# Order of the last sums and stores: chunks 3 and 4 moved ahead of 1 and 2, and one more scaling moved to ScalarE

## The chip, the cores and the metric

The kernel runs on one core of one Trainium2 chip. The metric is the device time of one execution in microseconds, lower is better. Three runs of the kernel before gave 246.12, 246.58 and 247.54 us (median 246.58).

## The reference

The input is 16 images (3 x 224 x 224) and 128 text tokens of 128 features for each image. The steps are:

```
h = tokens of 28x28 patches (64 of them + 1 class token), times a position table
h = concat([h, txt])                     # 16 x 193 x 128
h = h + attention(layernorm(h))          # linear attention, 8 heads, plus a 3-tap convolution
x = layernorm(h)
shared = (silu(x @ sw1) * (x @ sw3)) @ sw2
top 2 of 8 experts by score + bias, p = sigmoid(scores), normalised to sum 1
out = h + sum_k p_k * expert_k(x) + shared
```

Every token thus gets three additions at the end: its first expert's row, its second expert's row, and the row of the shared block.

## The kernel before

The 3088 tokens are held as 25 tiles (`J`) of up to 128 rows in `hrow` (128 x 25 x 128): for each of 8 groups of two images (`G`) one tile of patches and two of text, and a last tile `CLS` of 16 class tokens. Tokens that go to an expert are written to `xs_dram` by expert, and the experts run over 56 tiles (`TILES`), in eight buffers, with one software pipeline over all engines. GpSimd scatters each finished tile to `y_dram`, which has one row for each token and each of its two experts (k = 0 and 1; k = 0 is the expert with the lower number, so its rows are complete earlier).

Behind the experts comes the tail, which the change is about. `CHUNKS` cuts the 25 tiles into five chunks: 0, 1, 2, 3 with six tiles each, and 4 with the class tile alone. `y_rows` receives the rows from `y_dram`, with a semaphore `y_loaded[k][c]` for each k and chunk.

Five instruction streams meet there, each with an order written out by hand:

- SyncE (`sync`, lines 436 to 455) loads the chunks of k = 0, then those of k = 1 (line 444, 384 KB for a chunk of six tiles, 8 KB for chunk 4). Then it stores finished chunks in the order `FINISHED` (line 451), each after `fin_done`. `out_views(c)` gives four stores for a chunk of six tiles (two text ones of 128 KB, two patch ones of 64 KB) and one for chunk 4. In the first turn SyncE issues all of them; from the second turn on it issues every other one, and ScalarE the rest (line 794).
- VectorE (`vector`, lines 1339 to 1360) adds: `add_results(c, k)` adds chunk c's rows of expert k to `hrow`. For chunks 0 to 2 the rows arrive already weighted, and one instruction does (line 1336). Tiles from `FROM` = 18 on (chunks 3 and 4) come unweighted and need the multiplication by `weight`: one instruction for each tile (line 1330), unless ScalarE has scaled them first.
- ScalarE (`scalar`, lines 778 to 794): `late_results` scales the six tiles of chunk 3 for k = 1 in place (line 782) behind the last `shared_silu`.
- The shared block goes over the tokens in nine parts (`SH`, 384 columns each, the last one with 16). Parts 0 to 6 (`EARLY` = 6) have their first half ahead of the experts; parts 7 and 8 lie in the tail. One part is: TensorE `shared_up(c, 0)` and `(c, 1)`, ScalarE `shared_silu` (line 675), VectorE `shared_mul` into `hidden_of(c, m)` (line 1157), TensorE `shared_down` (line 1586), VectorE `shared_add` into `hrow` (lines 1163, 1166). Below, "mul(8, 0)" is `shared_mul` of part 8, half 0, and the like.
- `hidden_of(c, m)` chooses the buffer of the product: `xrow[m]` for parts 6 and 8, `sh_h[m]` for the others. `shared_mul(c, 0)` waits with `after(dve, sh_down, ...)` until the `shared_down` that reads the same buffer is done.

TensorE's order in the tail is up(7, 0), down(6), up(7, 1), up(8, 0), up(8, 1), down(7), down(8); the change leaves it alone.

Of the kernel before, what the change touches and what calls it, by code (L numbers as in the profile page):

```python
# [10 lines left out]
ALU = mybir.AluOpType  # L11
ACT = mybir.ActivationFunctionType
# [21 lines left out]
CLS = J - 1  # L34
NID = J * P
EARLIER = G - 2
FROM = 3 * EARLIER
LATE = J - FROM
# [64 lines left out]
def build(nc, patches, txt, w_tok, cls, pos, wqk, bqk, small, gate_b,  # L103
# [4 lines left out]
    with ctx:  # L108
# [9 lines left out]
        def sems(name, n):  # L118
# [31 lines left out]
        hrow = sb("hrow", [P, J, D])  # L150
# [5 lines left out]
        xrow = [sb(f"xrow{i}", [P, 3, D]) for i in range(2)]  # L156
# [48 lines left out]
        weight = sb("weight", [P, 2, LATE])  # L205
# [14 lines left out]
        sh_h = [sb(f"sh_h{m}", [P, 3 * P]) for m in range(2)]  # L220
# [13 lines left out]
        y_rows = xd[:].rearrange("p j k r -> p (j k r)")[:, 0:2 * J * D].rearrange("p (k j d) -> p k j d", k=2, d=D)  # L234

        YC = 6
        CHUNKS = [(a, min(a + YC, J)) for a in range(0, J, YC)]
        FINISHED = (0, 1, 3, 2, 4)

        first_loaded, second_loaded = sems("first_loaded", len(FIRST)), sems("second_loaded", 2)  # L240
        s_cst, s_wtok, s_cls, s_pos, s_wqk, s_bq, s_cols, s_ids, s_wexp = (
# [33 lines left out]
        sh_up, sh_act, sh_mul, sh_down, sh_add = (  # L275
            sem(n) for n in ("sh_up", "sh_act", "sh_mul", "sh_down", "sh_add"))
# [6 lines left out]
        y_loaded = [sems(f"y_loaded{k}_", len(CHUNKS)) for k in range(2)]  # L283
        scaled, fin_first, fin_done, out_sent = sem("scaled"), sem("fin_first"), sem("fin_done"), sem("out_sent")
# [3 lines left out]
        def after(eng, s, value):  # L288

            if not isinstance(value, int) or value > 0:  # L290
                eng.wait_ge(s, value)
# [25 lines left out]
        EARLY = 6  # L317

        def hidden_of(c, m):
            return xrow[m][:].rearrange("p t d -> p (t d)") if c in (EARLY, EARLY + 2) else sh_h[m]  # L320

        def shared_cols(c):
            return (384 * c, 384) if c < G else (CLS * P, B)
# [17 lines left out]
        def out_views(c):  # L341

            a, b = CHUNKS[c]
            if a == CLS:
                return [(out.rearrange("(b s) d -> b s d", s=SEQ)[:, 0, :], hrow[0:B, CLS, :])]
            g0, g1 = a // 3, b // 3
            o = out.rearrange("(g b s) d -> s b g d", b=2, s=SEQ)
            h = hrow[:, a:b, :].rearrange("p (g t) d -> p t g d", t=3)
            views = [(o[1 + NP_:SEQ, i, g0:g1, :], h[:, 1 + i]) for i in range(2)]
            return views + [(o[1:1 + NP_, :, g, :], hrow[:, 3 * g, :]) for g in range(g0, g1)]  # L350

        @block.sync
        def _(sp):
# [19 lines left out]
            for g in range(1, G):  # L373
                p = g % 2
# [3 lines left out]
                if g == 1:  # L378
                    for i in range(2):
                        a, b = SECOND[i:i + 2]  # L380
# [5 lines left out]
                if g == 1:  # L386
                    texts = txt[4:B].rearrange("(g b) t d -> t g b d", b=2)
                    rows = hrow[:, 6:CLS, :].rearrange("p (g t) d -> p g t d", t=3)
# [24 lines left out]
            rows = loaded_values("first_row", tab_r[0:1, 0:U], U, 0, E * CAP)  # L413
# [24 lines left out]
            for k in range(2):  # L438
                for u in range(U):
                    sp.wait_ge(y_sent[u], needed[k][u])  # L440
                for c in ((0, 1, 2, 3, 4), (0, 3, 4, 1, 2))[k]:
                    a, b = CHUNKS[c]
                    rows = rows_of(a)
                    sp.dma_start(y_rows[0:rows, k, a:b, :],
                                 y_dram[k * NID + a * P:k * NID + a * P + rows * (b - a), :].rearrange(
                                     "(j q) d -> q j d", q=rows)).then_inc(y_loaded[k][c], 16)

            for turn, c in enumerate(FINISHED):
                sp.wait_ge(fin_done, turn + 1)
                for dst, src in out_views(c)[0::(1 if turn < 1 else 2)]:  # L450
                    sp.dma_start(dst, src).then_inc(out_sent, 16)
            for u in range(U):
                sp.wait_ge(y_sent[u], 16 * (TILES // U))
# [3 lines left out]
        def _(act):  # L457
# [212 lines left out]
            def shared_silu(c, m):  # L670
                n = shared_cols(c)[1]

                act.wait_ge(sh_up, 2 * c + m + 1)
                after(act, sh_mul, 2 * c - 1 + m)
                A(sh_s[m][:, 0:n], bank[up_banks(c, m)[0]][:, 0:n], ACT.Silu).then_inc(sh_act, 1)  # L675
# [99 lines left out]

            expert_steps(act, act_step, 2)

            def late_results():

                act.wait_ge(y_loaded[1][len(CHUNKS) - 2], 16)  # L780
                for j in range(FROM, CLS):
                    last = A(y_rows[:, 1, j, :], y_rows[:, 1, j, :], ACT.Copy, scale=weight[:, 1, j - FROM:j - FROM + 1])
                last.then_inc(scaled, 1)

            act.wait_ge(weight_done, 1)
            shared_silu(EARLY + 1, 0)
            shared_silu(EARLY + 1, 1)
            shared_silu(EARLY + 2, 0)
            shared_silu(EARLY + 2, 1)
            late_results()  # L790
            for turn, c in list(enumerate(FINISHED))[1:]:
                act.wait_ge(fin_done, turn + 1)
                for dst, src in out_views(c)[1::2]:
                    act.dma_start(dst, src).then_inc(out_sent, 16)
# [81 lines left out]
        def _(dve):  # L876
            V = nc.vector
# [273 lines left out]
            def shared_mul(c, m):  # L1151
                n = shared_cols(c)[1]

                dve.wait_ge(sh_act, 2 * c + m + 1)
                if m == 0 and c != EARLY:
                    after(dve, sh_down, c - 1 if c > EARLY else c)
                V.tensor_tensor(hidden_of(c, m)[:, 0:n], sh_s[m][:, 0:n], bank[up_banks(c, m)[1]][:, 0:n], ALU.mult  # L1157
                                ).then_inc(sh_mul, 1)

# [161 lines left out]
            def add_results(c, k):  # L1321

                a, b = CHUNKS[c]
                rows = rows_of(a)
                dve.wait_ge(y_loaded[k][c], 16)
                if k == 1:
                    dve.wait_ge(fin_first, len(CHUNKS))
                if a == CLS or (b == CLS and k == 0):
                    for j in range(a, b):
                        last = V.scalar_tensor_tensor(  # L1330
                            out=hrow[0:rows, j, :], in0=y_rows[0:rows, k, j, :], scalar=weight[0:rows, k, j - FROM:j - FROM + 1],
                            in1=hrow[0:rows, j, :], op0=ALU.mult, op1=ALU.add)
                else:
                    if b == CLS:
                        dve.wait_ge(scaled, 1)
                    last = V.tensor_tensor(hrow[:, a:b, :], hrow[:, a:b, :], y_rows[:, k, a:b, :], ALU.add)
                last.then_inc(fin_done if k else fin_first, 1)

# [2 lines left out]
            add_results(0, 0)  # L1341
            add_results(1, 0)
            add_results(2, 0)
            add_results(3, 0)
            add_results(4, 0)
            shared_mul(EARLY + 1, 0)
            dve.wait_ge(fin_first, 5)
            shared_add(EARLY)
            add_results(0, 1)
            shared_mul(EARLY + 1, 1)  # L1350
            shared_mul(EARLY + 2, 0)
            shared_mul(EARLY + 2, 1)
            add_results(1, 1)
            shared_add(EARLY + 1)
            dve.wait_ge(sh_add, EARLY + 2)
            add_results(3, 1)
            add_results(2, 1)
            shared_add(EARLY + 2)
            dve.wait_ge(sh_add, EARLY + 3)
            add_results(4, 1)  # L1360

        @block.tensor
        def _(pe):
# [389 lines left out]
```

## Time and profile before

| | |
|---|---|
| median of three runs | 246.58 us |
| time of the profiled execution | 247.54 us |
| its span | 245.7 us |
| busy: TensorE, VectorE, ScalarE, GpSimd | 219.6, 186.5, 157.5, 131.7 us |
| tail, from the last experts' work to the end of the span | 229.8 to 245.7 us |

The profiled execution is one of the three. Its span is shorter than its time, since the span reaches from the first to the last recorded work. Times inside the trace count from the start of the span. "SPq" is SyncE's issuing of a DMA, "ACTq" ScalarE's; both take time on the engine that issues, and the data land later.

### The profile page before, as it was taken

The page shows a single profiled execution, that of the slowest core. Times are in us where ns is not written, and L with a number is a line of the kernel's source. Part 1 is how long each engine was busy: PE and PEld are TensorE (multiplying, and loading weights), DVE is VectorE, ACT ScalarE, POOL GpSimd, SP SyncE. Part 2 cuts the span into 40 slices and gives each one's busy share as a digit, 9 for nine tenths or more (in the row PEclk, how much of TensorE's full clock was granted, in tenths as well). Part 3 has the DMA queues.
Part 4 walks back from the last instruction along what each step waited for, and adds up shares of the span by engine and source line. Part 5 has one row for each costly group of instructions (what it writes and reads, how often), then busy time and mean ns, then how long its engine had stood idle before and what let it go on. Part 6 is the DMA issues. An engine that isn't in the chain of part 4 may idle for free.

```text
span 245.7 us, 5601 instructions
## 1 busy us (share of the span) xinstructions
PE 219.6 (89%) x1477; PEld 188.4 (77%) x1485; DVE 186.5 (76%) x711; ACT 157.5 (64%) x429; POOL 131.7 (54%) x178
## 2 busy tenths in 40 slices
PE   2868898989899999978989979999999999999970
PEld 2757787979798989856666657888888888888760
DVE  2547799998989898998987867666666666666774
ACT  3044786687768686868964165777777777777540
POOL 1300000338778787778767711666666666666710
PEclk9999999999999999999999999999999999999997
DMA  6999974051516101010112421414323333338397
GB/s 187 345 349 357 328 252 194 0 207 58 207 54 210 56 15 54 11 43 24 54 45 66 122 58 33 121 45 131 82 79 95 86 93 85 88 85 240 110 297 197
DMA packets 31566, 31.75 MB, mean 129 GB/s; under 512 B 4338, under 2 KB 27419, under 8 KB 30768
## 3 DMA queue, kind: packets, MB, share of 16 engines
q1 hardware_dynamic: 26824, 24.40, 33.4%
q0 software_dynamic: 3392, 6.38, 8.0%
q10 hardware_dynamic: 1320, 0.61, 0.9%
q8 instruction: 13, 0.21, 0.4%
q14 instruction: 17, 0.14, 0.3%
HBM read 22.83 MB, written 9.06 MB: 130 GB/s over the span
## 4 chain that ended last, share of the span: by engine, by line
PE 57%; DVE 23%; issue 6%; ACT 6%; SPq 3%; DMA 3%; DVEq 0%; ACTq 0%
PE bank L1668 16%; PE bank L1688 10%; PE bank L1677 5%; DVE att L954 3%; DVE att L947 3%; DVE st L888 3%; DMA xp_both<-in_patches 3%; PE bank L1586 2%; PE bank L1380 2%; PE bank L1657 2%; PE bank L1463 2%; PE bank L1449 2%; PE bank L1571 2%; PE bank L1574 2%; DVE hrow L996 2%
## 5 line engine op out<-in xcount | busy, mean ns | idle before, releaser
L870 POOL DMA_INDIRECT y_dram<-att,goal x56 | 55.8, 996 | 36.8 <-ACT att L766 36.2
L859 POOL DMA_INDIRECT xs_dram<-xd,pos_i x50 | 49.8, 995 | 23.6 <-issue 18.6
L1380 PE MATMUL bank<-wt,xp_both 128*128 128x128 f32 x288 | 39.9, 291 | 7.2 <-DMA xp_both<-in_patches 7.1
L1380 PEld LDWEIGHTS bank<-wt,xp_both 128*128 128x128 f32 x288 | 37.6, 204 | 8.8 <-DMA xp_both<-in_patches 5.7
L1688 PE MATMUL bank<-w_sb,att 128*128 x224 | 34.6, 277 | 0.0
L1296 DVE CAST xsT_h<-bank 128x128 fp32r<-128x128 f32 x56 | 16.3, 291 | 24.1 <-PE bank L1657 23.0
L752 ACT ACTIVATE att<-bank 128x256 f32<-128x256 f32 x56 | 21.5, 383 | 18.8 <-PE bank L1668 18.8
L1688 PEld LDWEIGHTS bank<-w_sb,att 128*128 128x128 f32 x224 | 29.4, 191 | 0.4 <-issue 0.2
L1668 PE MATMUL bank<-xp_both,xsT_h 128*128 x56 | 26.7, 478 | 0.7 <-DVE xsT_l L1298 0.7
L1309 DVE TENSOR_TENSOR att<-att,bank 128x256 f32<-128x256 f32 x56 | 23.2, 414 | 1.6 <-ACT att L752 1.6
L766 ACT ACTIVATE att<-bank,goal 128x128 f32<-128x128 f32 x56 | 20.6, 367 | 4.8 <-PE bank L1688 0.7
L1668 PE MATMUL bank<-xp_both,xsT_l 128*128 x56 | 22.1, 394 | 0.0
L1677 PE MATMUL bank<-cst,att 128*128 128x128 f32 x112 | 21.5, 274 | 0.6 <-DVE att L1309 0.6
L1668 PE MATMUL bank<-w,xsT_h 128*128 x56 | 21.9, 391 | 0.0
L759 ACT COPY att<-bank 128x256 f32<-128x256 f32 x56 | 20.8, 372 | 0.9 <-PE bank L1677 0.8
L1677 PEld LDWEIGHTS bank<-cst,att 128*128 128x128 f32 x112 | 13.8, 140 | 5.8 <-DVE att L1309 1.5
L1298 DVE TENSOR_TENSOR xsT_l<-bank,xsT_h 128x128 fp32r<-128x128 f32 x56 | 16.3, 291 | 1.9
L675 ACT ACTIVATE sh_s<-bank 128x384 f32<-128x384 f32 (+1 forms) x18 | 8.0, 456 | 15.0 <-PE bank L1574 14.0
L1657 PE MATMUL bank<-cst,xs_all 128*128 128x128 f32 x56 | 15.1, 272 | 0.7 <-issue 0.7
L1305 DVE COPY goal<-xs_all 128x2 f32<-128x2 f32 x56 | 15.0, 268 | 0.0
L1571 PE MATMUL bank<-x2T,sw 128*128 128x384 f32 (+1 forms) x36 | 13.9, 466 | 0.4 <-DVE sh_h L1157 0.4
L555 ACT ACTIVATE xrow<-hrow,nm,rs 128x128 f32<-128x128 f32 x24 | 10.9, 486 | 4.8 <-DVE nm L907 2.9
(224 smaller groups left out, 506.8 us busy)
## 6 DMA issues: line engine op xcount, KB each, us to landing
xp_both<-in_patches SPq DMA_DIRECT2D x6, 1152.0 KB, 5.0
xs_all<-xs_dram SPq DMA_DIRECT2D x56, 65.0 KB, 1.8
xd<-y_dram SPq DMA_DIRECT2D x8, 384.0 KB, 5.3
w<-in_w SPq DMA_DIRECT2D x2, 1024.0 KB, 11.0
y_dram<-att,goal POOLq DMA_INDIRECT x56, 2.4
xs_dram<-xd,pos_i POOLq DMA_INDIRECT x50, 2.3
xp_both<-in_patches SPq DMA_DIRECT2D x1, 768.0 KB, 5.6
hrow<-in_txt SPq DMA_DIRECT2D x2, 384.0 KB, 8.0
```

Of the source, the lines that this page charges most:

```text
L752: A(hs[q][:], bank[2 + q][:, 0:HID], ACT.Silu).then_inc(silu_done[at], 1)
L759: nc.scalar.copy(hmT[q][:], bank[4 + q][:, 0:HID].rearrange("p (m t) -> p m t", m=2)).then_inc(hmT_done[at], 1)
L766: A(ys[buf][:], bank[6 + q][:, 0:D], ACT.Copy, scale=goal[buf][:, 1:2]).then_inc(ys_done[at], 1)
L859: nc.gpsimd.indirect_dma_start(out=xs_dram[:, :], out_offset=bass.IndirectOffsetOnAxis(ap=pos_i[0:rows, j, k:k + 1], axis=0), in_=xd[0:row ...
L870: nc.gpsimd.indirect_dma_start(out=y_dram[:, :], out_offset=bass.IndirectOffsetOnAxis(ap=goal[u][:, 0:1].bitcast(I32), axis=0), in_=ys[u][ ...
L1309: V.tensor_tensor(hm[q][:], hs[q][:], bank[2 + q][:, HID:2 * HID], ALU.mult).then_inc(hm_done[at], 1)
L1380: M(ps[:, 0:D], xp[p][:, k, :], wt[:, k, :], start=(k == 0), stop=False)
L1571: M(bank[second][:, 0:n], sw13[:, HID + P * m:HID + P * m + P], x, start=True, stop=True)
L1657: T(bank[q][:, 0:P], xs[u][:, 0:D], ident).then_inc(tx_done[slot(u, 0)], 1)
L1668: last = M(bank[2 + q][:, 0:2 * HID], x[q][:], w[:, bass.ds(first * 2, 2 * HID)], start=(i == 0), stop=(i == 2))
L1677: last = T(bank[4 + q][:, P * m:P * m + P], hm[q][:, P * m:P * m + P], ident)
L1688: last = M(bank[6 + q][:, 0:D], hmT[q][:, m, :], w[:, bass.ds(first + m * D, D)], start=(m == 0), stop=(m == 1))
```

## The change

Edits, all in the tail:

1. Stores: `FINISHED` goes from (0, 1, 3, 2, 4) to (0, 3, 4, 1, 2). SyncE issues all stores of the first two turns (before: of the first), and ScalarE takes its half from the third turn on.
2. Loads of k = 1: order (3, 4, 0, 1, 2) instead of (0, 3, 4, 1, 2).
3. Scaling of chunk 3: ScalarE also scales the rows of k = 0, ahead of silu(7, 0), so VectorE adds them with one instruction instead of six.
4. Buffer: part 8 of the shared block is written to `sh_h`, where part 7 is, and no more to `xrow`; so mul(8, 0) waits for down(7) and no longer for down(6).
5. VectorE's order: chunk 4 ahead of chunk 3 for k = 0; `shared_add(6)` ahead of mul(7, 0); the first chunk of k = 1 behind mul(8, 1) (before: behind `shared_add(6)`); and chunk 1 and 2 of k = 1 at the very end.

```diff
-        FINISHED = (0, 1, 3, 2, 4)
+        FINISHED = (0, 3, 4, 1, 2)
...
-            return xrow[m][:].rearrange("p t d -> p (t d)") if c in (EARLY, EARLY + 2) else sh_h[m]
+            return xrow[m][:].rearrange("p t d -> p (t d)") if c == EARLY else sh_h[m]
...
-                for c in ((0, 1, 2, 3, 4), (0, 3, 4, 1, 2))[k]:
+                for c in ((0, 1, 2, 3, 4), (3, 4, 0, 1, 2))[k]:
...
-                for dst, src in out_views(c)[0::(1 if turn < 1 else 2)]:
+                for dst, src in out_views(c)[0::(1 if turn < 2 else 2)]:
...
-            def late_results():
-
-                act.wait_ge(y_loaded[1][len(CHUNKS) - 2], 16)
+            def late_results(k):
+
+                c = len(CHUNKS) - 2
+                act.wait_ge(y_loaded[k][c], 16)
                 for j in range(FROM, CLS):
-                    last = A(y_rows[:, 1, j, :], y_rows[:, 1, j, :], ACT.Copy, scale=weight[:, 1, j - FROM:j - FROM + 1])
+                    last = A(y_rows[:, k, j, :], y_rows[:, k, j, :], ACT.Copy, scale=weight[:, k, j - FROM:j - FROM + 1])
                 last.then_inc(scaled, 1)
...
             act.wait_ge(weight_done, 1)
+            late_results(0)
             shared_silu(EARLY + 1, 0)
             shared_silu(EARLY + 1, 1)
             shared_silu(EARLY + 2, 0)
             shared_silu(EARLY + 2, 1)
-            late_results()
-            for turn, c in list(enumerate(FINISHED))[1:]:
+            late_results(1)
+            for turn, c in list(enumerate(FINISHED))[2:]:
...
-                    after(dve, sh_down, c - 1 if c > EARLY else c)
+                    after(dve, sh_down, c - 1 if c == EARLY + 1 else c)
...
-                if a == CLS or (b == CLS and k == 0):
+                if a == CLS:
...
-                        dve.wait_ge(scaled, 1)
+                        dve.wait_ge(scaled, k + 1)
...
+            add_results(4, 0)
             add_results(3, 0)
-            add_results(4, 0)
-            shared_mul(EARLY + 1, 0)
             dve.wait_ge(fin_first, 5)
             shared_add(EARLY)
-            add_results(0, 1)
+            shared_mul(EARLY + 1, 0)
             shared_mul(EARLY + 1, 1)
             shared_mul(EARLY + 2, 0)
             shared_mul(EARLY + 2, 1)
-            add_results(1, 1)
+            add_results(0, 1)
             shared_add(EARLY + 1)
             dve.wait_ge(sh_add, EARLY + 2)
             add_results(3, 1)
-            add_results(2, 1)
             shared_add(EARLY + 2)
             dve.wait_ge(sh_add, EARLY + 3)
             add_results(4, 1)
+            add_results(1, 1)
+            add_results(2, 1)
```

## Rows read from the trace of the kernel before

**Rows 1.** The page: span, and the chain of waits by engine.
```profile
span 245.7 us, 5601 instructions
...
PE 57%; DVE 23%; issue 6%; ACT 6%; SPq 3%; DMA 3%; DVEq 0%; ACTq 0%
```

**Rows 2.** Timeline of VectorE in the tail: start us, us, engine, line, work [idle before].
```profile
229.83 2.69 DVE L1336 TENSOR_TENSOR hrow<-hrow,xd 128x768 f32<-128x768 f32 x3
232.43 1.91 DVE L1330 SCALAR_TENSOR_TENSOR hrow<-xd,weight,hrow 128x128 f32<-128x128 f32 x7
...
234.73 0.54 DVE L1163 TENSOR_TENSOR hrow<-bank,hrow 128x384 f32<-128x384 f32 x1
235.20 0.94 DVE L1336 TENSOR_TENSOR hrow<-hrow,xd 128x768 f32<-128x768 f32 x1
236.13 0.56 DVE L1157 TENSOR_TENSOR sh_h<-sh_s,bank 128x384 f32<-128x384 f32 x1
236.61 0.16 DVE L1157 TENSOR_TENSOR xrow<-sh_s,bank 128x16 f32<-128x16 f32 x1
237.00 0.17 DVE L1157 TENSOR_TENSOR xrow<-sh_s,bank 128x16 f32<-128x16 f32 x1 [0.23 <-ACT sh_s L675]
238.46 0.96 DVE L1336 TENSOR_TENSOR hrow<-hrow,xd 128x768 f32<-128x768 f32 x1 [1.29 <-DMA xd<-y_dram]
239.34 0.55 DVE L1163 TENSOR_TENSOR hrow<-bank,hrow 128x384 f32<-128x384 f32 x1
239.92 1.83 DVE L1336 TENSOR_TENSOR hrow<-hrow,xd 128x768 f32<-128x768 f32 x2
241.67 0.27 DVE L1166 TENSOR_TENSOR hrow<-bank,hrow 16x128 f32<-16x128 f32 x1
241.97 0.34 DVE L1330 SCALAR_TENSOR_TENSOR hrow<-xd,weight,hrow 16x128 f32<-16x128 f32 x1
```

**Rows 3.** Timeline of ScalarE, 231.69 to 238.7 us, same columns.
```profile
231.69 0.37 ACT L766 ACTIVATE att<-bank,goal 128x128 f32<-128x128 f32 x1 [0.33 <-PE bank L1688]
...
235.61 0.56 ACT L675 ACTIVATE sh_s<-bank 128x384 f32<-128x384 f32 x2 [2.09 <-PE bank L1574]
...
236.86 1.85 ACT L782 ACTIVATE xd<-xd,weight 128x128 f32<-128x128 f32 x6
```

**Rows 4.** Timeline of TensorE: the end of up(8, 1), down(7) and down(8).
```profile
236.00 0.38 PE L1574 MATMUL bank<-x2T,sw 128*128 128x16 f32 x2
...
236.84 1.58 PE L1586 MATMUL bank<-sw_sb,sh_h 128*128 128x128 f32 x12 [0.46 <-DVE xrow L1157]
...
239.94 0.61 PE L1586 MATMUL bank<-sw_sb,xrow 128*16 128x128 f32 x4 [1.53 <-DVE hrow L1163]
```

**Rows 5.** Line 444: last load of k = 0, third load of k = 1, landing of all.
```profile
223.85 1.60 SPq L444 DMA_DIRECT2D xd<-y_dram  x1
...
232.39 0.54 SPq L444 DMA_DIRECT2D xd<-y_dram  x1
...
DMA to landing us min/median/max: 3.5/5.2/6.8
```

**Rows 6.** Timeline of SyncE's issues of line 451 one by one.
```profile
236.17 0.38 SPq L451 DMA_DIRECT2D out_tokens<-hrow  x1
236.59 0.47 SPq L451 DMA_DIRECT2D out_tokens<-hrow  x1
237.10 0.67 SPq L451 DMA_DIRECT2D out_tokens<-hrow  x1
237.83 0.58 SPq L451 DMA_DIRECT2D out_tokens<-hrow  x1
...
241.33 0.55 SPq L451 DMA_DIRECT2D out_tokens<-hrow  x1
...
243.15 0.59 SPq L451 DMA_DIRECT2D out_tokens<-hrow  x1
```

**Rows 7.** Windows of all engines: us, busy (x) of each, PEclk, DMA share, GB/s.
```profile
242.00:244.00 2.00, 0.00 (x0) 0.00 (x0) 0.32 (x1) 0.00 (x0) 0.00 (x0) 0.76 1.03 284
```

More of the change, by code:

```diff
@@ L1327, in add_results @@
                     dve.wait_ge(fin_first, len(CHUNKS))
-                if a == CLS or (b == CLS and k == 0):
[L1329 to L1332, printed above, removed]
+                if a == CLS:
+                    last = V.scalar_tensor_tensor(
+                        out=hrow[0:rows, CLS, :], in0=y_rows[0:rows, k, CLS, :], scalar=weight[0:rows, k, CLS - FROM:LATE],
+                        in1=hrow[0:rows, CLS, :], op0=ALU.mult, op1=ALU.add)
                 else:
                     if b == CLS:
-                        dve.wait_ge(scaled, 1)
+                        dve.wait_ge(scaled, k + 1)
                     last = V.tensor_tensor(hrow[:, a:b, :], hrow[:, a:b, :], y_rows[:, k, a:b, :], ALU.add)
```

## The prediction

> **What bounds the kernel now.** I read the page first, for the chain of waits; then VectorE's timeline of the tail, then those of ScalarE, TensorE and SyncE's queue, since the edits touch nothing that comes earlier. TensorE carries 57% of the chain and VectorE 23% [rows 1]; TensorE's part is the expert loop, which ends before the tail. From 229.83 us on the chain is VectorE's. It is busy without a gap to 237.17 us but for 0.23, then idle 1.29 us for chunk 1 of the k = 1 loads, and from 238.46 it is busy to 242.31 [rows 2]. Behind each finished chunk stand its stores. SyncE issues the first four at 236.17, 236.59, 237.10 and 237.83, when chunk 0 is finished at 236.14, and its last one at 243.15, chunk 4's, 0.8 us behind VectorE's end [rows 6]. So SyncE's queue is already a little behind at the very end: its issues from 241.33 to 243.15 stand back to back, three steps in 1.82 us, 0.61 us each. The span ends at 245.7 us [rows 1], 2.55 us behind the start of that last issue. That remainder (landing and wait) I keep.
>
> **The change part by part.** I walk through the tail with new times.
>
> *Scaling on ScalarE (edit 3).* ScalarE is free at 231.69 + 0.37 = 232.06 us [rows 3]. The k = 0 rows are there: the last of those loads is issued at 223.85 and no load takes over 6.8 us, so by 230.65 [rows 5]. The six scalings take 1.85 us, as the ones of k = 1 do [rows 3]: to 233.9. VectorE has done chunks 0 to 2 at 232.52 and chunk 4 (one 0.34 instruction) at about 232.8 [rows 2]; it then waits for ScalarE to 233.95 and adds chunk 3 in 0.95: 234.9. Before, the seven multiply-adds ended at 234.34 and a mul(7, 0) of 0.54 stood behind. What queues behind this wait on VectorE is shared_add(6), now 234.95 to 235.5, and mul(7, 0), to 236.0. Before, both were done at 235.27 [rows 2]. The cover for those 0.7 us is silu(7, 1), which TensorE lets start only at 235.61 and which takes some 0.5 [rows 3], so mul(7, 1) stays at 236.13 to 236.69. Without that cover each 0.1 us here would cost 0.1; the slack is 0.13, and I take 0, with 0.3 as the upper end. Silu(7, 0), put behind the scaling, ends at about 234.4, ahead of its reader at 235.5. Up(8, 1) now waits for mul(7, 0) at 236.0; the one of before ran to 236.38 [rows 4] and the new one is done by 236.7, when down(7) becomes free to start. Nothing is gained here: removing 0.8 us of work from VectorE is paid by the wait.
>
> *Buffer (edit 4).* Before, mul(8, 0) ran at 236.61. Now it waits for down(7), which can't start until mul(7, 1) is done: 236.84, 1.58 us, to 238.42 [rows 4]. This wait is new and the trace of before has nothing like it in this place. Its lower bound is nothing, if the read of the buffer were over when mul(7, 1) ends; its upper bound is the whole of down(7) plus some 0.3. I take the whole, since the semaphore comes with its last matmul: mul(8, 0) and mul(8, 1) from 238.45 to 238.75. Queued behind the waiting instruction are the first addition of k = 1 and everything later on VectorE, and through it down(8) and every store.
>
> *Order of VectorE and of the loads (edits 2 and 5).* Chunk 0 of k = 1 is now the third load, issued near 232.39; 6.8 us would bring it by 239.2, the nearest row for such a place (5.2 us, the median) by 237.6 [rows 5]. I take the latter, so it hides behind the wait; at the worst it costs 0.5. Then: chunk 0 at 238.7 to 239.65 (0.95), shared_add(7) to 240.15, chunk 3 to 241.1 (its scaling still ends at 238.7 [rows 3], hidden), shared_add(8) to 241.35 (down(8) takes 0.61 behind shared_add(7) [rows 4], so 240.8, hidden), chunk 4 to 241.65, chunks 1 and 2 in 1.83 to 243.45 [rows 2]. VectorE ends 1.15 us later than before (242.31), and the first chunk is finished at 239.65 where it was at 236.14: 3.5 us later.
>
> *Stores (edit 1).* SyncE issued 11 stores and now issues 13: 4 (chunk 0), 4 (chunk 3), 1 (chunk 4), 2 and 2. The first starts at 239.68. Its first four go as the four of before, 2.24 us with the start of the fifth 0.04 behind: the fifth starts at 241.95 [rows 6]. By then chunk 3 is ready, and each later chunk is ready before the queue comes to it, so all eight further steps are back to back: 8 x 0.61 = 4.9 us, the thirteenth starts at 246.8. Before, the last started at 243.15: 3.65 us later. Bounds for the step: 0.42 (the first step of a burst) and 0.73 (the longest, 237.10 to 237.83 [rows 6]) give 245.3 to 247.8, +2.2 to +4.6. ScalarE's queue has six stores before and four now, and ends near 244.5: never last.
>
> Here a rule speaks against this reckoning. The trace has SyncE at one issue for each 0.61 us, back to back, with 64 to 128 KB in each [rows 6]. The Trainium skill (DMA: Bandwidth & Descriptors, "Issuing engines are not separate DMA queues") says that issuing from several engines saves only the sequencer's time to start a DMA, "which is usually small relative to the DMA itself". By that rule taking two stores from ScalarE is nearly free and the sum would be the first rival's. The rows of before bear it out only where the queue isn't full.
>
> **Sum.** +3.65 us from SyncE's queue, of which VectorE's delay of the first chunk gives the start and the queue hides VectorE's own later end. The profiled execution took 247.54 us, 1.84 more than its span; with the change I expect a span of 249.3 and 251.2 us by that execution. The median of the three runs is 0.96 lower, so 250.2 us is what I predict for the median. Something under 0.5% (1.2 us) a measurement of this kernel can't tell from no change.
>
> **Rivals.**
>
> *VectorE sets the end.* If the issues overlap, or are short with SyncE alone storing, the queue is empty when chunk 2 is finished at 243.45; its two issues start at 243.5 and 243.9 to 244.1, 0.85 us later than before's last: 247.4 us by the median. For it: four issues of before took 0.38 when the queue was idle, and the longer ones stand while 284 GB/s were moved with the DMA engines full [rows 7]; after the change SyncE stores alone to 242.6. The bytes don't forbid it: 3088 rows of 512 bytes are 1.58 MB, 5.6 us at 284 GB/s from 239.7, so done at about 245.3, and they would end no later than VectorE's chain lets them. Against it: chunk 0's four stores, also from SyncE alone, took 0.56 on average. It decides if the mean of 12 steps falls below 0.36 us. Chance 0.12.
>
> *The wait for down(7) is short.* If mul(8, 0) runs about when it did, additions start at the landing of chunk 0, 237.2 to 237.6, the queue at 238.1 to 238.5, and the last issue starts at 245.2 to 245.6: +2.1 to +2.5, 248.8 us. For it: ends of matmuls are modelled. Against: the count that is waited for comes with the twelfth matmul, whatever their modelled lengths. Chance 0.08.
>
> *The queue backs up.* Loads show a step of 1.60 us when earlier ones still stood [rows 5]. Thirteen stores in a row could do so; three steps of over a microsecond would give +5.5: 252.1 us. Against: stores are a third of a load's size, and no step of theirs passed 0.73. Chance 0.05.
>
> *The tail closes up (the other side).* Chunk 4's single store stands behind chunk 2's in SyncE's queue before, and its issue is what ends last. With chunk 2 last, its four stores end on two queues, the last of before's at 242.6 to 242.85, so up to 0.5 us could go: 246.1 us. The place is the end of SyncE's queue; it decides only if chunk 2 is finished and SyncE free by 242.0. By my walk these are 243.45 and about 245.6, so it needs the first chunk some 2 to 3 us earlier than the order of VectorE's instructions lets it be. Chance 0.02. That the change does not do what it says (an equal time, 246.6) I give 0.01.
>
> **Numbers.** My forecast holds 0.72 and its own range is 248.8 to 251.2 us (from +2.2 to +4.6). The range that leaves 2 in 10 out takes the short wait in and goes a little up for the backed-up queue: 248.4 to 251.6. Slower by over 0.5% has all but the last two rivals and most of the first one, whose +0.85 is 0.35%: that one gives 0.07 to "within" and 0.05 to "slower". So faster 0.02, same 0.08, slower 0.90.
>
> **What would show it.** Right: VectorE idle over 1.2 us ahead of line 1157's first 16-column product, released by TensorE's line of down(7); chunk 0 of k = 1 finished near 239.65; SyncE's 13 issues without a gap to about 247.4; the plain addition of chunk 3 for k = 0 behind a wait for ScalarE. ScalarE's stores done long before SyncE's. Wrong: gaps between SyncE's issues with line 1336 as releaser (then VectorE sets the end), a step well off 0.61, or a silu(7, 1) or mul(7, 1) that starts later than 235.6 and 236.1. A time below 248.4 would mean that the queue was not the bound.

## The result and the profile after

The changed kernel takes 250.95 us (median of four runs, 250.84 to 251.36) against 246.74 us of the kernel before beside it: a ratio of 1.016, with a 95% interval from 1.013 to 1.019, so 4.2 us slower. A second comparison with more runs (below) gave 1.015 (1.011 to 1.019). Predicted were 250.2 us.

The profiled execution took 250.12 us, with a span of 248.3 us. The chain of waits of its page (shares by engine) has TensorE as before, less of VectorE, and 1% of SyncE's queue, where before had 3% [rows 1]:

```profile
span 248.3 us, 5612 instructions
...
PE 57%; DVE 19%; issue 7%; ACT 6%; POOL 4%; DMA 4%; SPq 1%; DVEq 0%; POOLq 0%; ACTq 0%
```

That small share hides where the loss is, as the chain is followed back through VectorE's work and the landings. The timelines show it. VectorE in the tail of the changed kernel (start us, us, engine, line, work, idle before it); its lines from 1159 on have moved down by one or two against the kernel before:

```profile
229.06 2.69 DVE L1337 TENSOR_TENSOR hrow<-hrow,xd 128x768 f32<-128x768 f32 x3
231.66 0.33 DVE L1331 SCALAR_TENSOR_TENSOR hrow<-xd,weight,hrow 16x128 f32<-16x128 f32 x1
233.14 0.96 DVE L1337 TENSOR_TENSOR hrow<-hrow,xd 128x768 f32<-128x768 f32 x1 [1.15 <-ACT xd L783]
234.13 0.56 DVE L1165 TENSOR_TENSOR hrow<-bank,hrow 128x384 f32<-128x384 f32 x1
234.61 0.54 DVE L1159 TENSOR_TENSOR sh_h<-sh_s,bank 128x384 f32<-128x384 f32 x1
235.37 0.56 DVE L1159 TENSOR_TENSOR sh_h<-sh_s,bank 128x384 f32<-128x384 f32 x1 [0.21 <-ACT sh_s L675]
237.75 0.25 DVE L1159 TENSOR_TENSOR sh_h<-sh_s,bank 128x16 f32<-128x16 f32 x2 [1.83 <-PE bank L1587]
237.92 0.95 DVE L1337 TENSOR_TENSOR hrow<-hrow,xd 128x768 f32<-128x768 f32 x1
...
240.82 1.81 DVE L1337 TENSOR_TENSOR hrow<-hrow,xd 128x768 f32<-128x768 f32 x2
```

The part ahead of the tail varies from run to run, so I count times in the tail from the start of VectorE's first addition of the results: 229.83 us before [rows 2], 229.06 us here. The length of a tail is the span, which the page rounds to 0.1 us, less this start. By that clock mul(7, 1), the row at 235.37, starts at 6.31 us (before 6.30). Then the two differ. Before, VectorE went straight on to part 8 and waited later for a load [rows 2]; now it stands for 1.83 us, until the last matmul of down(7), and only then comes to the first chunk of k = 1. That one is finished at 9.81 us; before it was at 6.31.

SyncE's stores in the changed kernel, first all together and then the first and the last of the 13:

```profile
238.90 7.55 SPq L451 DMA_DIRECT2D out_tokens<-hrow  x13
...
238.90 0.38 SPq L451 DMA_DIRECT2D out_tokens<-hrow  x1
...
245.90 0.55 SPq L451 DMA_DIRECT2D out_tokens<-hrow  x1
```

They run from 9.84 to 17.39 us of the tail without a pause. The last one starts at 16.84 us, where before it was 13.32 [rows 6]: 3.52 us later. VectorE is done at 13.57 us and ScalarE's four issues are over at 15.3, so for its last 2 us the queue is the only thing that works: no other engine computes or issues. From the last issue to the end are 2.40 us, before 2.55, which makes a tail of 19.24 against 15.87 us: +3.37.

The summary of that line in the changed kernel (duration of an issue, then time to landing, each as minimum, median, maximum):

```profile
L451 SPq DMA_DIRECT2D out_tokens<-hrow x13: 383/555/657, 238.9 to 245.9; - x13
...
DMA to landing us min/median/max: 1.9/2.0/2.2
```

A store takes 0.56 us to issue and 2.0 us to land. The windows of the changed kernel (us, busy of each engine, PEclk, DMA share, GB/s) tell whether this queue or the bytes hold the end:

```profile
240.90:242.90 2.00, 0.00 (x0) 0.00 (x0) 1.73 (x2) 0.00 (x0) 0.00 (x0) 0.76 0.52 139
242.90:244.90 2.00, 0.00 (x0) 0.00 (x0) 0.00 (x0) 0.00 (x0) 0.00 (x0) 0.50 1.03 283
244.90:246.90 2.00, 0.00 (x0) 0.00 (x0) 0.00 (x0) 0.00 (x0) 0.00 (x0) 0.50 0.75 204
```

The DMA engines are full, at 283 GB/s, only while ScalarE's four stores are moved beside SyncE's. Before that SyncE's stores alone make 139 GB/s, and behind it, with little of ScalarE's left, it is 204 GB/s: the engines wait for issues.

### The profile page after: what moved, and what is told of

Same layout as the page of the kernel before. It is cut to its first block, busy times and chain, and to the rows that moved or that the text cites. A ratio compares the mean times of both kernels' runs of the same rounds, so it can differ in the third digit from the quotient of the medians.

```text
span 248.3 us, 5612 instructions
## 1 busy us (share of the span) xinstructions
PE 221.4 (89%) x1485; PEld 189.5 (76%) x1485; DVE 186.1 (75%) x706; ACT 159.4 (64%) x435; POOL 134.4 (54%) x178
## 4 chain that ended last, share of the span: by engine, by line
PE 57%; DVE 19%; issue 7%; ACT 6%; POOL 4%; DMA 4%; SPq 1%; DVEq 0%; POOLq 0%; ACTq 0%
PE bank L1669 15%; PE bank L1689 10%; PE bank L1678 5%; PE bank L1381 5%; POOL xs_dram L861 4%; DVE att L956 3%; DVE att L949 3%; DVE st L890 3%; PE bank L1658 3%; PE bank L1464 2%; PE bank L1450 2%; PE bank L1484 2%; DMA xp_both<-in_patches 2%; DVE hrow L998 2%; PE bank L1587 2%
## 5 line engine op out<-in xcount | busy, mean ns | idle before, releaser
L861 POOL DMA_INDIRECT xs_dram<-xd,pos_i x50 | 52.2, 1044 | 21.8 <-issue 18.9
L1381 PE MATMUL bank<-wt,xp_both 128*128 128x128 f32 x288 | 40.7, 296 | 5.0 <-DMA xp_both<-in_patches 5.0
L1381 PEld LDWEIGHTS bank<-wt,xp_both 128*128 128x128 f32 x288 | 38.5, 208 | 6.3 <-DMA xp_both<-in_patches 5.3
L1658 PE MATMUL bank<-cst,xs_all 128*128 128x128 f32 x56 | 15.3, 273 | 1.4 <-DMA xs_all<-xs_dram 1.4
L1587 PEld LDWEIGHTS bank<-sw_sb,sh_h 128*128 128x128 f32 (+1 forms) x88 | 10.4, 187 | 5.2 <-DVE hrow L1165 2.2
```

What stands on the lines that cost most here:

```text
L861: nc.gpsimd.indirect_dma_start(out=xs_dram[:, :], out_offset=bass.IndirectOffsetOnAxis(ap=pos_i[0:rows, j, k:k + 1], axis=0), in_=xd[0:row ...
L1381: M(ps[:, 0:D], xp[p][:, k, :], wt[:, k, :], start=(k == 0), stop=False)
L1658: T(bank[q][:, 0:P], xs[u][:, 0:D], ident).then_inc(tx_done[slot(u, 0)], 1)
```

## The experiments

Each verdict rests first on the tail of the profiled execution, whose VectorE chain repeats within a few hundredths of a microsecond in the changed kernel and its variants, and second on the ratio of times. Each tail is that of one execution. For the kernel before there is one such trace, and in two of its variants (13 issues on SyncE, and the first attempt below) the k = 1 loads began 0.65 us later than in it and held VectorE up, so a few tenths against before can be chance. The times alone don't tell the kernels with one edit undone from the changed one, as their intervals overlap with its own; they do tell the one with both. The kernels that take the change apart stand here; the tail is 15.87 us in the kernel before and 19.24 in the changed one.

| kernel | tail us | against before | ratio of times to before (95%) |
|---|---|---|---|
| changed | 19.24 | +3.37 | 1.016 (1.013 to 1.019) |
| changed again | 19.30 | +3.43 | 1.015 (1.011 to 1.019) |
| changed, one store split undone | 18.48 | +2.61 | 1.013 (1.009 to 1.017) |
| changed, part 8 in xrow | 17.99 | +2.12 | 1.013 (1.009 to 1.017) |
| changed, all stores shared | 17.49 | +1.62 | 1.010 (1.006 to 1.014) |
| changed, both of these | 16.36 | +0.49 | 1.003 (1.001 to 1.006) |
| changed, scaling undone | 19.25 | +3.38 | single run, no ratio |
| before, 13 issues on SyncE | 17.04 | +1.17 | 1.005 (1.002 to 1.008) |
| before, part 8 in sh_h | 16.15 | +0.28 | 1.002 (1.000 to 1.005) |

**One store split undone.** SyncE has 11 issues, as before the change.

```diff
-                for dst, src in out_views(c)[0::(1 if turn < 2 else 2)]:
+                for dst, src in out_views(c)[0::(1 if turn < 1 else 2)]:
...
-            for turn, c in list(enumerate(FINISHED))[2:]:
+            for turn, c in list(enumerate(FINISHED))[1:]:
```

> The changed kernel, but with ScalarE taking half of chunk 3's stores, so that SyncE has 11 issues and not 13. Queue theory (SyncE's issues set the end, 0.6 us each back to back): the last issue starts at the fifth's 241.18 plus six steps of 0.47 to 0.64, at 244.7 instead of 245.90, so 1.2 us faster than the changed kernel, 249.8 us. VectorE theory (its later end alone makes the loss): no change, 251.0 us. Byte theory (the DMA engines are full): no change, 251.0 us.

The time is 250.0 us, where 249.8 was expected. The queue is shorter, and the end follows it, although VectorE's chain is the same to 0.02 us. SyncE's issues in this kernel:

```profile
239.47 6.76 SPq L451 DMA_DIRECT2D out_tokens<-hrow  x11
```

The last one starts 0.8 us earlier by the tail, not the 1.2 that I had expected: one issue took 0.81 us, where none on SyncE took over 0.66 in the changed kernel, and behind the fourth issue none was as short as the 0.47 and 0.43 there. The long one began when ScalarE's last issue had ended, so it is not explained by that. That VectorE's chain alone, or the bytes, set the end of the changed kernel is out.

**Part 8 back in xrow.** This undoes the buffer edit, and with it the wait for down(7).

```diff
-            return xrow[m][:].rearrange("p t d -> p (t d)") if c == EARLY else sh_h[m]
+            return xrow[m][:].rearrange("p t d -> p (t d)") if c in (EARLY, EARLY + 2) else sh_h[m]
...
-                    after(dve, sh_down, c - 1 if c == EARLY + 1 else c)
+                    after(dve, sh_down, c - 1 if c > EARLY else c)
```

> The changed kernel, but with part 8 of the shared block in xrow as before, so that mul(8, 0) waits for down(6) and not for down(7). Queue theory: VectorE's 1.83 us stall at the first 16-column product goes, chunk 0 of k = 1 is finished when its load lets it, 237.5 to 237.8 instead of 238.87, and all 13 issues move up by that: 1.1 to 1.4 us faster than the changed kernel, 249.7 us. The rival that the stall was covered by the load of chunk 0 anyway (landing at 237.5 or later): no gain, 251.0 us, and the wait of line 1337 is then for the DMA.

VectorE's timeline of this kernel, where the 1.83 us stood:

```profile
236.82 0.55 DVE L1159 TENSOR_TENSOR sh_h<-sh_s,bank 128x384 f32<-128x384 f32 x1 [0.21 <-ACT sh_s L675]
237.29 0.17 DVE L1159 TENSOR_TENSOR xrow<-sh_s,bank 128x16 f32<-128x16 f32 x1
237.69 0.17 DVE L1159 TENSOR_TENSOR xrow<-sh_s,bank 128x16 f32<-128x16 f32 x1 [0.23 <-ACT sh_s L675]
237.77 0.95 DVE L1337 TENSOR_TENSOR hrow<-hrow,xd 128x768 f32<-128x768 f32 x1
239.13 0.56 DVE L1165 TENSOR_TENSOR hrow<-bank,hrow 128x384 f32<-128x384 f32 x1 [0.41 <-PE bank L1587]
```

The addition of chunk 0 starts without waiting for its load, 1.6 us earlier by the tail (7.26 against 8.86). The rival that the load covered the stall is out. The tail is 1.25 us shorter and not 1.6, since with 13 issues all on SyncE some steps grew (the longest issue took 0.85 us, next to ScalarE's).

**All stores shared from the first turn.** SyncE 9 issues, ScalarE 8. This goes beyond undoing the edit: the kernel before had 11 and 6.

```diff
-                for dst, src in out_views(c)[0::(1 if turn < 2 else 2)]:
+                for dst, src in out_views(c)[0::2]:
...
-            for turn, c in list(enumerate(FINISHED))[2:]:
+            for turn, c in list(enumerate(FINISHED)):
```

> The changed kernel, but with stores shared from the first turn on: SyncE 9, ScalarE 8. Queue theory: SyncE isn't behind any more, the last issue follows chunk 2's sum (242.63) at 243.2 to 243.4 instead of 245.90: 2.6 us faster, 248.4 us, and what is left, about 1.6 us over the kernel before, is VectorE's. VectorE theory and byte theory: no change, 251.0 us.

The tail falls by 1.75 us and not by 2.6. The last issue starts at 14.78 us and not at 14.2, and behind it 2.71 us pass, not 2.40. A window over this kernel's stores shows what took over:

```profile
241.26:246.26 5.00, 0.10 (x1) 0.00 (x0) 2.70 (x5) 0.00 (x0) 0.00 (x0) 0.83 1.03 271
```

For five microseconds the DMA engines are full at 271 GB/s. From the first store, at 240.26, to the end are 7.64 us. But SyncE's queue isn't out of the way either. Its summary in this kernel:

```profile
L451 SPq DMA_DIRECT2D out_tokens<-hrow x9: 383/555/691, 240.3 to 245.2; - x9
...
DMA to landing us min/median/max: 1.9/2.2/2.5
```

Its last seven issues stand back to back from 11.31 us of the tail, and the last one starts 1.2 us behind VectorE's end. A store lands 2.2 us after its issue in the median and 2.5 at most, against 2.0 and 2.2 in the changed kernel, so the full engines delay it by a few tenths. The bytes and the shared queues come out nearly alike here, and no run separates them.

**Both together.** Part 8 in xrow and all stores shared (9 issues on SyncE, not the 11 of before); orders of sums, loads and stores, and the scaling, stay as changed.

```diff
-            return xrow[m][:].rearrange("p t d -> p (t d)") if c == EARLY else sh_h[m]
+            return xrow[m][:].rearrange("p t d -> p (t d)") if c in (EARLY, EARLY + 2) else sh_h[m]
...
-                for dst, src in out_views(c)[0::(1 if turn < 2 else 2)]:
+                for dst, src in out_views(c)[0::2]:
...
-            for turn, c in list(enumerate(FINISHED))[2:]:
+            for turn, c in list(enumerate(FINISHED)):
```

> The changed kernel with both suspects undone: part 8 in xrow, and stores shared from the first turn (SyncE 9, ScalarE 8). By 'tail' I mean the time from VectorE's first line 1336/1337 addition to the end of the span: before 15.87 us, changed 19.24, with xrow alone 17.99, with shared stores alone 17.49. If late first sum and SyncE's queue are the whole loss, this one has its first store at 8.2 us and then needs the 7.6 us in which the shared-stores kernel moved 1.58 MB: a tail of 15.9 us, the same as before, a time within 0.5% of the kernel before. If the order of sums or the scaling on ScalarE costs something of its own, the tail stays above 16.5 us.

The tail is 16.36 us: above the 15.9 of the theory, below the 16.5 from which I would have looked for another cause. So 2.88 of the 3.37 us (85%) go with these two edits. But 9 issues are fewer than before's 11, so this isn't exactly the change's share. With 11, the fifth issue would start at 10.53 us, as with xrow alone; six steps of 0.59 to 0.655 us (the means of the changed kernel and of the one with one split undone) and 2.40 us behind the last would make a tail of 16.5 to 16.9 us. By this estimate from those runs, 2.4 to 2.8 us of the loss belong to the two edits and 0.6 to 1.0 us to the new order; a kernel with exactly both undone wasn't run. In this kernel the DMA engines have room between chunk 0 (finished at 8.2 us) and chunk 3 (finished at 10.2 us), as the windows show, the first of them from 8.26 to 10.16 us of the tail:

```profile
236.90:238.80 1.90, 0.94 (x7) 0.44 (x6) 1.50 (x3) 0.62 (x3) 0.00 (x0) 1.00 0.71 194
```

That this room is the 0.5 us is my reading; no run took it away alone. SyncE's issues allow another: the last seven stand back to back from 10.20 us, the last one starts at 13.65 (before 13.32), and 2.71 us follow it (before 2.55), which makes the same 0.5 us.

**Half the rows in each store.** Each store of a six-tile chunk takes only the first 64 of 128 partitions, so the output is only half written; the number of DMAs is the same.

```diff
-            views = [(o[1 + NP_:SEQ, i, g0:g1, :], h[:, 1 + i]) for i in range(2)]
-            return views + [(o[1:1 + NP_, :, g, :], hrow[:, 3 * g, :]) for g in range(g0, g1)]
+            views = [(o[1 + NP_:1 + NP_ + 64, i, g0:g1, :], h[0:64, 1 + i]) for i in range(2)]
+            return views + [(o[1:33, :, g, :], hrow[0:64, 3 * g, :]) for g in range(g0, g1)]
```

> The changed kernel, but each store of a chunk of six tiles takes only half of its rows (half of the partitions; so half of the descriptors and bytes, 0.8 MB in all; the rest of the output is not written), with the same 17 DMAs. If a step of SyncE's queue is the instruction's own cost (0.6 us whatever is moved), the 13 steps still take 7.0 us and the tail stays 19.0 to 19.2 us. If the step follows what the issue before it has to hand over, the small class store being followed by the shortest back-to-back steps (0.43 and 0.47 us against 0.59), steps fall to 0.45 us or less and the tail to 17.3 us or less.

SyncE's 13 issues take from 239.97 to 248.47 us in this kernel. The summary of their line (duration ns min/median/max):

```profile
L451 SPq DMA_DIRECT2D out_tokens<-hrow x13: 586/606/726, 240.0 to 247.9; - x13
```

With half the bytes the 13 issues take 8.50 us instead of 7.55 and the tail is 20.17 us, 0.9 longer, in a single run. The step is the cost of issuing; it doesn't shrink with what is moved. My second theory (a step follows the size of the transfer ahead of it) is out. That it even grew, and that the short first issue (0.38) has gone, I did not expect. These stores differ from the others in more than bytes (64 partitions instead of 128), so why stays open.

**Scaling undone in the changed kernel.** VectorE does six multiply-adds for chunk 3, k = 0, again.

```diff
-            late_results(0)
...
-                if a == CLS:
+                if a == CLS or (b == CLS and k == 0):
```

> The changed kernel with the ScalarE scaling of chunk 3, k = 0, undone (VectorE does six multiply-adds again). My account: VectorE's wait of 1.15 us goes, its work grows by 0.8, mul(7, 1) still starts at 6.31 us of the tail because silu(7, 1) lets it, and the tail stays 19.2 us. If the moved scaling costs or gains something at the end, the tail moves by up to 0.8.

The tail is 19.25 us. VectorE is busy where it waited, and waits 0.73 instead of 0.21 us for silu(7, 1), which starts mul(7, 1) at 6.30 us either way. The moved scaling neither costs nor gains.

**13 issues on SyncE in the kernel before.** Only the second turn's sharing is taken away.

```diff
-                for dst, src in out_views(c)[0::(1 if turn < 1 else 2)]:
+                for dst, src in out_views(c)[0::(1 if turn < 2 else 2)]:
...
-            for turn, c in list(enumerate(FINISHED))[1:]:
+            for turn, c in list(enumerate(FINISHED))[2:]:
```

> The kernel before with one thing alone: SyncE issues all four stores of its second turn (chunk 1), so 13 in all. Queue theory: the four begin at 239.45 and take 2.25 us, then five more of 0.6: the last starts at 244.1 instead of 243.15, 0.95 us slower, 247.7 us. If issues are nearly free: 246.7 us. The other 3.2 us of the change must then come from the later first sum.

The time is 0.7 us over the kernel before (247.9 against 247.2), the tail 1.17 over. But part of that is something else. VectorE's waits in this kernel:

```profile
DVE hrow L1336 <- DMA xd<-y_dram: 1.8, 2, 1.1
```

VectorE waited for two loads and not for one: the k = 1 loads began 2.22 us into the tail, before 1.56, and the first store came 0.8 us later. The sign is the one expected; its size can't be read off this run.

**Part 8 in sh_h in the kernel before.** The buffer edit alone.

```diff
-            return xrow[m][:].rearrange("p t d -> p (t d)") if c in (EARLY, EARLY + 2) else sh_h[m]
+            return xrow[m][:].rearrange("p t d -> p (t d)") if c == EARLY else sh_h[m]
...
-                    after(dve, sh_down, c - 1 if c > EARLY else c)
+                    after(dve, sh_down, c - 1 if c == EARLY + 1 else c)
```

> The kernel before with one thing alone: part 8 of the shared block in sh_h, so that mul(8, 0) waits for down(7). There VectorE stands idle for the load of chunk 1 at this very place (to 8.63 us of the tail), and down(7) ends at 8.59. So I expect mul(8, 0) and (8, 1) at 8.6 to 8.8, the next sum 0.25 us later than before, and a tail of at most 16.2 us: no change that a time shows. If the edit itself were bad wherever it stands, it would cost its 1.25 us here too.

VectorE's timeline of this kernel around the wait:

```profile
236.03 0.96 DVE L1336 TENSOR_TENSOR hrow<-hrow,xd 128x768 f32<-128x768 f32 x1
236.90 0.55 DVE L1157 TENSOR_TENSOR sh_h<-sh_s,bank 128x384 f32<-128x384 f32 x1
239.28 0.25 DVE L1157 TENSOR_TENSOR sh_h<-sh_s,bank 128x16 f32<-128x16 f32 x2 [1.83 <-PE bank L1586]
239.45 0.95 DVE L1336 TENSOR_TENSOR hrow<-hrow,xd 128x768 f32<-128x768 f32 x1
```

The same wait of 1.83 us stands there, but chunk 0 is finished ahead of it, and the chunk behind it would have waited for its load anyway [rows 2]. The tail grows by 0.28 us, the time not clearly. The same edit costs 1.25 us in one order of the sums and 0.28 in the other.

**The changed kernel again**, with no edit.

> The changed kernel once more beside the kernel before. The two profiles differ by 3.4 us in the tail; the first comparison of times gave 4.2 us. If the tail is all, more runs should bring the difference to 3.4 to 3.8 us, a ratio of 1.014 to 1.0155; the part ahead of the tail scatters by up to 1.9 us from one execution to the next.

1.0152 is within what was expected. The tail was 19.30 us. The start of the tail in the profiled executions of all kernels lies between 228.64 and 230.90 us, with no order by kernel that I can see. The two ratios amount to 3.8 and 4.0 us, the tails to 3.4; the second interval begins at 1.011, 2.8 us, so the tail can be all of it, but whether something ahead of it adds half a microsecond can't be told from these runs.

**Three attempts at a kernel better than both.** They start from the kernel before. It has a hole in its DMA traffic, and after it the traffic runs full to the end (windows of the kernel before):

```profile
239.17:240.17 1.00, 0.23 (x2) 0.21 (x3) 0.96 (x3) 0.00 (x0) 0.00 (x0) 1.00 0.38 109
...
242.17:243.17 1.00, 0.00 (x0) 0.00 (x0) 0.14 (x1) 0.00 (x0) 0.00 (x0) 0.94 1.03 280
243.17:244.17 1.00, 0.00 (x0) 0.00 (x0) 0.00 (x0) 0.00 (x0) 0.00 (x0) 0.50 1.04 288
```

The first attempt lets VectorE weight and add chunk 3 in its idle time, the sum order being 3, 1, then part 7 of the shared block, then 2. ScalarE scales nothing and shares all stores, and chunk 3 counts as finished with `shared_add(7)`:

```diff
+            add_results(3, 1)
+            dve.wait_ge(scaled, 1)
             add_results(1, 1)
             shared_add(EARLY + 1)
-            dve.wait_ge(sh_add, EARLY + 2)
-            add_results(3, 1)
             add_results(2, 1)
             shared_add(EARLY + 2)
```

> A version meant to beat both: the kernel before, with VectorE doing the weighted addition of chunk 3, k = 1, itself in its idle 1.3 us (six multiply-adds, 1.75 us) instead of waiting for ScalarE's scaling; ScalarE, free of the scaling, shares the stores from the first turn. By VectorE's chain chunk 2 is finished 0.65 us earlier and chunk 4 too: a tail of 15.2 us, 0.25% faster. If the DMA engines' 285 GB/s set the end of the kernel before, less comes out: the stores' bytes can only move up into the hole at 9.0 to 9.9 us of the tail; then 15.5 us, which a time can't tell from before.

VectorE ended at 12.35 us of the tail, earlier than before (12.48), and the tail was 16.74 us, longer. The six multiply-adds fill the idle time and push chunk 1 back from 9.6 to 10.5 us. The hole in the traffic grows, as the windows of this kernel show, and what is left to store then needs its time:

```profile
239.60:240.60 1.00, 0.56 (x4) 0.30 (x4) 1.00 (x2) 0.00 (x0) 0.00 (x0) 1.00 0.15 41
240.60:243.60 3.00, 0.05 (x1) 0.00 (x0) 0.78 (x3) 0.00 (x0) 0.00 (x0) 0.74 1.07 283
```

Much of the difference is the later start of the loads (2.21 us into the tail, for which VectorE waited 0.54): mul(8, 1), ahead of the multiply-adds, already starts at 7.72 us instead of 7.17. Of the 0.9 us on chunk 1 that leaves some 0.3 to the multiply-adds. The ratio is 1.0015 (0.999 to 1.004).

The second attempt only loads chunk 1 second:

```diff
-                for c in ((0, 1, 2, 3, 4), (0, 3, 4, 1, 2))[k]:
+                for c in ((0, 1, 2, 3, 4), (0, 1, 3, 4, 2))[k]:
```

> A version meant to beat both: the kernel before with one edit, the k = 1 loads in the order 0, 1, 3, 4, 2 instead of 0, 3, 4, 1, 2. The kernel before leaves VectorE idle for 1.29 us for chunk 1's load and the DMA engines half empty from 9.3 to 10.3 us of its tail; after that they run at 280 GB/s to the end. With chunk 1 loaded second, its sum comes at 7.3 to 8.2 us instead of 8.6 to 9.6, its stores start in the hole, and all later sums move up by 0.5 to 0.8. If the moved bytes set the end: a tail of 15.1 us instead of 15.9, 0.3% faster. If chunk 3's scaling, which waits for its load, falls behind instead, nothing is won.

Chunk 1 was finished at 8.2 us as expected, but the caution at the end of the expectation came true. VectorE's timeline of this kernel:

```profile
238.04 0.56 DVE L1163 TENSOR_TENSOR hrow<-bank,hrow 128x384 f32<-128x384 f32 x1 [0.41 <-PE bank L1586]
239.57 1.83 DVE L1336 TENSOR_TENSOR hrow<-hrow,xd 128x768 f32<-128x768 f32 x2 [0.96 <-ACT xd L782]
```

Chunk 3's load landed later, ScalarE's scaling with it, and VectorE waited 0.96 us for that. Tail 15.98 us, ratio 1.001 (0.998 to 1.003): no gain.

The third attempt adds to the second that ScalarE scales only three tiles of chunk 3 and VectorE adds the other three with multiply-adds.

```diff
-                for j in range(FROM, CLS):
+                for j in range(FROM, FROM + 3):
...
+                        for j in range(FROM + 3, b):
+                            V.scalar_tensor_tensor(
+                                out=hrow[:, j, :], in0=y_rows[:, k, j, :], scalar=weight[:, k, j - FROM:j - FROM + 1],
+                                in1=hrow[:, j, :], op0=ALU.mult, op1=ALU.add)
```

> The load-order version once more, with chunk 3's weighting for k = 1 shared: ScalarE scales three tiles, VectorE adds the other three with multiply-adds. In the load-order run VectorE stood idle 0.96 us for ScalarE's six scalings, which had waited for chunk 3's later load. Now the three scalings end at 9.1 us of the tail, VectorE adds chunk 3 from 9.2 to 10.5 instead of 10.15 to 11.1, and chunk 2 is finished at 11.4 instead of 11.97 (kernel before: 11.92). The last issue starts at 12.8 and the tail is 15.3 to 15.5 us against 15.9: 0.2% faster, more than the tail scatters, less than a time can tell. If SyncE's issues of chunk 1 or the moved bytes hold the end, the tail stays 15.9.

Its tail is 15.48 us, as expected 0.4 shorter than before, and its profiled execution took 246.27 us. The comparison of times says otherwise: 247.67 against 246.88 us, a ratio of 1.004 (1.001 to 1.006). The profiled execution was the fastest of the twelve, with the highest granted clock of TensorE, 0.998 of full speed. The twelve had 0.991 in the median, the kernel before 0.995 beside them, and the execution with the lowest clock, 0.984, took 248.25 us. So a part of the difference can lie in the clock. Why the rest of the gain of the tail doesn't appear in the times stays open. That the order of loads makes the tail more dependent on when the loads start (1.55 to 2.39 us into the tail in these runs) is a guess that wasn't tried. It isn't shown to be a better kernel, and by the times the kernel before stays the fastest.

## Why the prediction was right, and where it was off

*The scaling* went as worked out: ScalarE to 4 us of the tail, VectorE waiting 1.15 us, mul(7, 1) unmoved. Undoing it changed the tail by 0.01 us.

*The wait for down(7)* was the whole of it, as taken: predicted start of mul(8, 0) 8.62 us into the tail, measured 8.69. Undone alone it gave a tail of +2.12 over the kernel before; the rival of the short wait had been priced at +2.1 to +2.5.

*The load of chunk 0* never held VectorE, and had landed by 7.26 us of the tail in the xrow run. I had taken 7.8; nothing hung on it.

*VectorE's order.* First chunk finished at 9.82 predicted, 9.81 measured; last at 13.62, measured 13.57.

*The queue.* First store 9.85 predicted, 9.84 measured. Last issue 16.97 predicted, 16.84 measured: the eight later steps took 0.59 on average instead of the 0.61 that I had from three steps of before, as two of the issues took only 0.43 and 0.47. All twelve steps took 0.58 on average, far from the 0.36 below which VectorE would have set the end. ScalarE's queue ended at 15.32 us, where I had 14.7, without effect. The rule of the Trainium skill (DMA: Bandwidth & Descriptors, "Issuing engines are not separate DMA queues"), that starting a DMA is usually small beside the DMA itself, holds here for one DMA: 0.56 us to issue, 2.0 us in the median to landing. For thirteen in a row it didn't: they take 7.55 us to issue, and sharing them from the first turn took 1.75 us off the tail.

*The step that was off: the first rival's price.* I said that with issues free the end would follow VectorE at +0.85 us, and that the bytes would be done at 245.3. I counted the bytes from the first store's issue and left out that about 2 us to landing and end come on top. The shared-stores run is the nearest to that case, though SyncE still has nine issues there: 7.64 us from the first store to the end and +1.62 us in the tail. Its last issue starts at 14.78 us, where the rival had about 14.2, and 2.71 us follow instead of 2.55. So VectorE isn't next behind the queue: what is left of the queue and the bytes are, and how they share the difference wasn't separated.

*From span to time.* 250.2 us was 0.75 too low, though the tail came out 0.26 us shorter than predicted (19.24 against 19.5, in microseconds of tail). The mis-sized term is the step from the profile to the median. I took the kernel before's 0.96 us between its profiled execution and its median over to the changed kernel. There the profiled execution was the faster one (250.12 against a median of 250.95). Such a distance is chance: the nineteen executions of the changed kernel on record in that comparison lie between 249.55 and 251.90 us, with a median of 250.76. So the 0.75 us say nothing about the mechanism; the tail does. That the part ahead of the tail accounts for it is argued, not shown: the tail began 0.77 us earlier in the changed kernel's profiled execution than in the one before, and only profiled executions have a trace.

## What to carry to other kernels

Read the engine that issues the last stores like a compute engine: a number of issues times a cost of each (0.58 us on average here, and no less with half the bytes), starting when the first result is ready. A buffer that saves a wait is worth what stands behind the wait in program order: the same edit cost 1.25 us with a store's input behind it and 0.28 us with that input ahead. And an idle gap isn't free to fill if what fills it delays the next store: in the first attempt chunk 1 came 0.9 us later, some 0.3 of it by the work put into the gap.

## What the runs showed of the hardware that was not expected

- Issues of stores with 64 partitions took 0.606 us in the median (0.586 to 0.726), those with 128 partitions 0.555 (0.383 to 0.657), so half the data cost more to issue.
- SyncE and ScalarE issued side by side without slowing each other on the whole. In the shared-stores kernel each of SyncE's nine issues had one of ScalarE's beside it, and they took 0.54 us on average, as the thirteen of the changed kernel did.
- Single issues took longer: 0.85 us on SyncE with part 8 in xrow, beside ScalarE's, and 0.81 us with one store split undone, when ScalarE's last had just ended. ScalarE's own went up to 0.80 us in the kernel before. Why is open.
